# Four changes of order in the tree stage of an audio tower: last scores ahead of the matches, next rows turned behind the slots, next pair's signs inside the places, carry-over behind the picks

## The chip, the cores and the metric
The kernel runs on one core of a Trainium2 chip. The metric is the device time of one execution in microseconds; the median of three runs counts.

## What is computed
Four stages over a batch of 8 sequences: a convolution of 16 taps (750 rows become 735), attention, a tree-shaped feed-forward layer, a state-space scan and a layer of eight experts, each on normalised rows and added back. The change lies in the tree stage. Cut to it, the reference is:

```
h = conv(x); h = h + attention(layernorm(h))
flat = layernorm(h).reshape(B * S, 64)
current = 0                                        # the root, per token
for _ in range(8):                                 # 8 levels, 255 nodes
    score = dot(flat, w1s[current]) + b1s[current]
    nodes.append(current); logits.append(score)
    current = current * 2 + (sign(score) + 1) // 2 + 1
weights = gelu(abs(logits))
h = h + sum_i (flat @ w2s[nodes_i] + b2s[nodes_i]) * weights_i
h = h + scan(layernorm(h)); h = h + experts(layernorm(h))
```

## The kernel before, in words
Every engine has its own program, in an order written out by hand; counting semaphores tie them together. The batch is worked on in four pairs of sequences (t = 0 to 3). Rows lie on 105 partitions, with 7 tokens of each sequence on one.

The tree stage decides for each token which of 32 groups of nodes (its path through the first five levels) it belongs to, and writes the token and its weights to a row of `sorted_dram` in which the tokens of a group stand together. Per pair:

- TensorE `rows_turned` (L828, 28 matmul records) turns the normalised rows to channels, ScalarE `rows_out` (L1287) copies them out. TensorE `score` (L846) then scores all 255 nodes in four parts: a0 and b0 for 420 of a sequence's columns, a1 and b1 for the other 315; a are the inner nodes, b the last level. ScalarE `score_out` (L1297) adds the bias.
- VectorE `bit` (L1756) makes the signs of the inner scores, for part 0 and part 1. TensorE `match` (L858) multiplies them by the table of paths, and VectorE `pick` (L1766) keeps those scores whose path matches: a0, b0, a1, b1.
- TensorE `slots` (L868) gathers the kept scores into 12 slots per token, first part 0, then part 1. ScalarE `slots_out` (L1303) copies, TensorE `slots_back` (L876) turns back, and ScalarE `raw_out` (L1313) and `weights` (L1318, L1322) make the scores per token and their GELU.
- VectorE `groups_of` (L1779 "signed", L1781, L1782, L1783 "count") finds the group. TensorE `ranks` (L883, L884) sums over the partitions. VectorE `weight_parts` (L1789 to L1792) splits the weights, `places` (L1799 "upto" to L1811 "past", L1812 "jump" to L1817 "row") computes the row number of each of the 14 token columns, and `carry_on` (L1822 to L1826) brings the counters of the groups forward to the next pair.
- GpSimd scatters the 14 columns with one indirect DMA each (L537), once "row" of the pair is there.

VectorE goes through the `step`s with a wait for each result before the next instruction. TensorE's score b1 of the next pair waits for "past", whose input lies in its bank; the matches wait for their sign and for the copied scores. In pair 0 VectorE also normalises the last pair (`variance` L1744, which waits for ScalarE's `square` L1280, and `normal` L1749), and GpSimd computes its root (L519).

When all 56 scatters have landed, SyncE loads the sorted tokens (L452, `sorted_dram` to `front`), and the tile loop begins: 80 tiles of 128 sorted tokens, with the node weights of one group each. The scan and the experts follow.

Of the kernel before, what the change touches and what calls it, by code (L numbers as in the profile page):

```python
# [188 lines left out]
def program(nc, x, conv_r, conv_i, phase, att_k, att_q, att_v, att_r, att_bk, att_bq, att_c, head_mask, ident, tree_1, tree_2, tree_b2,  # L189
            tree_b, tree_s, path, sel_w, tri, tree_n, ssm_a, ssm_b, ssm_c, ssm_dt, ssm_bd, ssm_d, sel_d, sel_y,  # L190
            moe_r, moe_1, moe_b1, moe_2, moe_b2, sel_e, out):
    with ExitStack() as ctx:
# [494 lines left out]
        def _(pe):  # L687
# [212 lines left out]
            for t in range(B // 2):  # L900
                more = t < last_pair
                slots(t, 0)
                if more:
                    rows_turned(t + 1)
                slots(t, 1)
                slots_back(t)
                if more:
                    score(t + 1, "a0")
                    score(t + 1, "a1")
                ranks(t)  # L910
                if more:
                    score(t + 1, "b0")
                    for name in ("a0", "b0", "a1"):
                        match(t + 1, name)
                    score(t + 1, "b1")
                    match(t + 1, "b1")
            pe.wait_ge(t_tab, TABLE.index("group") + 1)
            pe.transpose(ps[0:1, banks(last_pair)["z"], 0:NT], col[0:NT, 1:2], idm[0:NT, 0:NT]).then_inc(t_rank, 1)

# [293 lines left out]
        def _(act):  # L1213
# [68 lines left out]
            def rows_out(t):  # L1282

                at = banks(t)["x"]
                act.wait_ge(t_turn, t + 1)
                for m, (lo, hi) in enumerate(TREE_COLS):
                    act.activation(xt[:, t % 2, lo:hi], ps[:, at + m, 0:hi - lo], ACT.Copy).then_inc(t_xt, 1)  # L1287
# [53 lines left out]
                score_out(0, name)  # L1341
            for t in range(B // 2):
                slots_out(t, 0)
                if t < B // 2 - 1:
                    rows_out(t + 1)
                slots_out(t, 1)
                raw_out(t)
                weights(t)
                if t == 0:
                    square(B // 2 - 1)  # L1350
                if t < B // 2 - 1:
                    for name in SCORES:
                        score_out(t + 1, name)
# [228 lines left out]
        def _(dve):  # L1582
# [211 lines left out]
            def places(t):  # L1794

                u, v = t % 2, (t + 1) % 2
                rank = ps[0:P, banks(t)["y"], 0:PRE * GB].rearrange("p (g i) -> p g i", g=PRE)
                dve.wait_ge(t_rank, t + 1)
                step(t, "upto", dve.tensor_copy(total[:, 1:PRE + 1], rank[:, :, SPAN]))  # L1799
                step(t, "own", dve.tensor_tensor(own, total[:, 1:PRE + 1], total[:, 0:PRE], ALU.subtract))  # L1800
                step(t, "seen", dve.tensor_tensor(seen[:, v, :], seen[:, u, :], own, ALU.add))
                step(t, "round", dve.tensor_scalar(cnti, seen[:, v, :], float(TILE - 1), None, ALU.add))
                step(t, "page_int", dve.tensor_scalar(cnti, cnti, 7, None, ALU.logical_shift_right))
                step(t, "pages", dve.tensor_copy(pages[:, v, :], cnti))
                step(t, "new", dve.tensor_tensor(new, pages[:, v, :], pages[:, u, :], ALU.subtract))
                step(t, "carry", dve.tensor_tensor(new[:, 0:1], new[:, 0:1], ends[:, t - 1, PRE - 1:PRE] if t else none, ALU.add))
                step(t, "end", dve.tensor_tensor_scan(ends[:, t, :], new, new, 0.0, ALU.add, ALU.max))
                step(t, "shift", dve.tensor_tensor(shift, ends[:, t, :], pages[:, v, :], ALU.subtract))
                step(t, "step", dve.scalar_tensor_tensor(step_, shift, float(TILE), offset[:, u, :], ALU.mult, ALU.subtract))
                step(t, "edge", dve.tensor_tensor(edge, total[:, 0:PRE], edge0, ALU.add))  # L1810
                step(t, "past", dve.tensor_tensor(past, rank[:, :, 0:SPAN], per_group(edge), ALU.subtract))  # L1811
                step(t, "jump", dve.scalar_tensor_tensor(jump, past, 0.0, per_group(step_), ALU.is_ge, ALU.mult))  # L1812
                step(t, "jumped", dve.tensor_tensor(past, past, jump, ALU.add))
                step(t, "placed", dve.tensor_tensor(past, past, per_group(lift), ALU.add))
                step(t, "mine", dve.tensor_tensor(past, past, hot[:, :, 0:SPAN], ALU.mult))
                step(t, "place", dve.tensor_reduce(place, past.rearrange("p g i -> p i g"), AX, ALU.add))
                step(t, "row", dve.tensor_copy(sli[:, SPAN * t:SPAN * t + SPAN], place))  # L1817
# [58 lines left out]
            for t in range(B // 2):  # L1876
                groups_of(t)
                if t == 0:
                    variance(last_pair)
                weight_parts(t)  # L1880
                places(t)
                if t < last_pair:
                    carry_on(t)
                if t == 0:
                    normal(last_pair)
                if t < last_pair:
                    for m in range(2):
                        bit(t + 1, m)
                    for name in PICKS:
                        pick(t + 1, name)  # L1890
            page_table()

            def product(t, p, groups):
# [349 lines left out]
```

## Time and profile before
| what | us |
|---|---|
| median of three runs (732.68 to 738.64) | 733.13 |
| the profiled execution | 729.79 |
| its span, first to last instruction | 727.5 |

The span is what the rows of the trace cover; the profiled execution takes a little more around it. TensorE is busy for 519.8 us of the span, VectorE for 510.1, ScalarE for 294.7 and GpSimd for 372.9. The tree stage lies between about 145 and 260 us from the start of the span. In the timeline one row is a run of equal instructions of one engine: its start, the time from its start to its end, line, operation, tiles and number. The square bracket holds the idle time of the engine ahead of it and what ended that. TensorE's float32 matmuls stand in the trace as two records each.

### The profile page before, as it was taken

To read this page: it belongs to the slowest core of one execution; us is meant where nothing else is said; L and a number is where in the kernel's file an instruction comes from. 1 tells how busy PE (TensorE), PEld (TensorE's weight loads), DVE (VectorE), ACT (ScalarE), POOL (GpSimd) and SP (SyncE) were. 2 spreads that over 40 slices of the span, in tenths; PEclk is the share of its full clock that TensorE was granted. 3 is DMA by queue.
4 is the path that set the end of the run, shared out by engine and by line. 5 is a ranking of instruction groups with operands and counts; after the bars stand their busy time and mean duration, and the time that the engine had idled before them with its cause. 6 is when DMAs were issued, how large, how long until landed. Compare 5 with 4: busy or idle time off the path is not lost.

```text
span 727.5 us, 11131 instructions
## 1 busy us (share of the span) xinstructions
PE 519.8 (71%) x3843; PEld 299.0 (41%) x3843; DVE 510.1 (70%) x762; ACT 294.7 (41%) x596; POOL 372.9 (51%) x306
## 2 busy tenths in 40 slices
PE   4996488683454039999986568577678757788986
PEld 2554377541121028888863212222223222244432
DVE  4234557777756328888986598799998889756553
ACT  1222332541231026666745354364364443345442
POOL 3013412225556620002777899887787796755230
PEclk9998698786776559999997597797796675599998
DMA  7221675000000083003213211001001000000001
GB/s 169 65 73 52 227 246 154 0 1 15 17 23 22 23 162 61 0 0 84 44 35 88 56 31 27 23 10 34 21 6 36 22 1 1 0 1 1 22 22 41
DMA packets 42967, 34.82 MB, mean 48 GB/s; under 512 B 29474, under 2 KB 37990, under 8 KB 42929
## 3 DMA queue, kind: packets, MB, share of 16 engines
q1 hardware_dynamic: 37904, 26.74, 14.3%
q0 software_dynamic: 5024, 7.59, 4.1%
q8 instruction: 22, 0.36, 0.2%
q14 instruction: 17, 0.13, 0.1%
HBM read 19.23 MB, written 11.07 MB: 42 GB/s over the span
## 4 chain that ended last, share of the span: by engine, by line
PE 42%; DVE 25%; POOL 14%; issue 12%; ACT 4%; DMA 2%; SPq 0%; DVEq 0%; POOLq 0%; ACTq 0%
PE ps L955 6%; PE ps L699 5%; PE ps L938 4%; POOL front L559 4%; DVE rear L2087 3%; POOL rear L659 3%; PE ps L1148 2%; PE ps L1088 2%; PE ps L1179 2%; PE ps L1097 2%; POOL sorted_dram L537 2%; DVE front L2087 2%; DVE rear L2047 2%; PE ps L868 2%; DVE front L2111 1%
## 5 line engine op out<-in xcount | busy, mean ns | idle before, releaser
L1097 PE MATMUL ps<-front,mid 96*128 96x512 bf16 (+1 forms) x256 | 74.4, 404 | 55.4 <-DVE rear L2047 36.7
L559 POOL DMA_INDIRECT front<-y_dram,sli x56 | 63.0, 1125 | 95.8 <-DMA y_dram<-front 80.6
L1902 DVE TENSOR_TENSOR mid<-ps,mid 128x768 f32<-128x768 f32 x80 | 72.6, 949 | 22.5 <-PE ps L938 22.4
L659 POOL TENSOR_TENSOR rear<-rear 128x736 f32<-128x736 f32 x43 | 77.8, 1815 | 17.9 <-PE ps L1088 11.5
L537 POOL DMA_INDIRECT sorted_dram<-rows,sli x56 | 55.7, 994 | 38.2 <-issue 15.8
L2087 DVE TENSOR_TENSOR_SCAN rear<-ps,rear 128x736 f32<-128x736 f32 x43 | 72.0, 1679 | 1.6 <-issue 1.1
L1515 ACT ACTIVATE ps<-ps,mid 128x736 f32<-128x736 f32 x64 | 54.3, 849 | 46.4 <-PE ps L1097 46.2
L1097 PEld LDWEIGHTS ps<-front,mid 96*128 96x128 bf16 x256 | 23.0, 111 | 107.6 <-issue 71.8
L955 PE MATMUL ps<-mid 128*64 128x128 f32 x960 | 60.8, 277 | 0.0
L2047 DVE TENSOR_TENSOR rear<-ps,rear 128x736 f32<-128x736 f32 x53 | 48.8, 921 | 11.9 <-PE ps L1097 8.8
L955 PEld LDWEIGHTS ps<-mid 128*64 128x64 f32 x960 | 53.1, 139 | 0.0
L2111 DVE TENSOR_TENSOR front<-front,ps 128x736 f32<-128x736 f32 x32 | 29.5, 921 | 32.8 <-PE ps L1163 23.4
L699 PE MATMUL ps<-mid,front 128*64 128x368 f32 (+1 forms) x256 | 41.8, 485 | 10.5 <-DMA mid<-in_x 10.5
L659 POOL TENSOR_TENSOR rear<-front,rear 128x736 f32<-128x736 f32 x21 | 38.1, 1814 | 10.0 <-PE ps L1088 5.2
L1561 ACT ACTIVATE front<-ps,mid 128x736 f32<-128x736 f32 x32 | 27.9, 871 | 31.9 <-PE ps L1148 31.9
L938 PE MATMUL ps<-mid,selw 108*128 108x128 bf16 x480 | 35.7, 226 | 5.8 <-issue 2.8
L1088 PE MATMUL ps<-rear,mid 128*32 128x368 f32 x256 | 36.5, 653 | 0.0
L1148 PE MATMUL ps<-front 64*128 64x368 f32 x128 | 36.1, 517 | 0.0
L2087 DVE TENSOR_TENSOR_SCAN front<-ps,rear 128x736 f32<-128x736 f32 x21 | 35.3, 1680 | 1.1 <-POOL rear L644 0.6
L1897 DVE COPY mid<-rear 128x416 f32 x80 | 26.9, 378 | 13.0 <-PE ps L955 11.6
L938 PEld LDWEIGHTS ps<-mid,selw 108*128 108x128 bf16 x480 | 28.6, 101 | 13.2 <-issue 13.2
L1297 ACT ACTIVATE mid<-ps,tb 128x840 f32<-128x840 f32 (+1 forms) x16 | 13.6, 870 | 47.0 <-PE ps L846 47.0
(316 smaller groups left out, 1133.2 us busy)
## 6 DMA issues: line engine op xcount, KB each, us to landing
rear<-in_tree SPq DMA_DIRECT2D x1, 6144.0 KB, 20.1
front<-rear SPq DMA_DIRECT2D x36, 92.0 KB, 2.1
sorted_dram<-rear POOLq DMA_DIRECT2D x1, 3280.0 KB, 14.1
front<-sorted_dram SPq DMA_DIRECT2D x3, 984.0 KB, 10.6
mid<-in_x SPq DMA_DIRECT2D x8, 187.5 KB, 4.1
mid<-in_x SPq DMA_DIRECT2D x8, 187.2 KB, 4.6
xi_dram<-xn SPq DMA_DIRECT2D x8, 183.8 KB, 2.1
front<-xi_dram SPq DMA_DIRECT2D x8, 183.8 KB, 3.0
```

The costliest lines, as they stand in the source:

```text
L537: pool.indirect_dma_start(out=sorted_dram[:, :], out_offset=bass.IndirectOffsetOnAxis(ap=sli[:, i:i + 1], axis=0), in_=rows[:, i, :], in_o ...
L559: pool.indirect_dma_start(out=yg[:, i, :], out_offset=None, in_=y_dram[0:TILE * STORE_AT[i // SPAN + 1], :], in_offset=bass.IndirectOffset ...
L659: pool.tensor_tensor(hc[:, n % 4, :], hs_of(n), crep[:, n // 8 % 2, :], ALU.mult).then_inc(hc_pool, 1)
L699: last = pe.matmul(ps[D * r:D * r + D, 2 * (q % 2) + m, 0:hi - lo], weff[:, k * D:(k + 1) * D], xw[:, 2 * (q % 2) + r, 2 * k + lo:2 * k + ...
L938: last = pe.matmul(ps[:, 2 * i + c // 4, (c % 4) * TILE:(c % 4 + 1) * TILE], selw[:, c * 128:(c + 1) * 128], wt[:, 2 * p + i, :], start=Tr ...
L955: last = pe.matmul(ps[D * i:D * i + D, 4 + p, 0:TILE], gw[:, 2 * p + i, c * D:(c + 1) * D], zz[:, 2 * p + i, c * TILE:(c + 1) * TILE], sta ...
L1088: last = pe.matmul(ps[at:at + 32, 6, 0:HALF], sely[:, 24 - 8 * (g % 4):56 - 8 * (g % 4)], hc[:, n % 4, m * HALF:(m + 1) * HALF], start=Fal ...
L1097: last = pe.matmul(wide_ps[:, base + lo:base + hi], sel, stk[q % 2][:, lane // 4, k * SW + lo:k * SW + hi], start=True, stop=True)
L1515: act.activation(decay(n), decay(n), ACT.Exp, scale=asc[:, ORDER[k] % 8:ORDER[k] % 8 + 1]).then_inc(da_act, 1)
L1902: dve.tensor_tensor(zz[:, 2 * p + i, :].rearrange("p (c t) -> p c t", c=CH), ps[:, 2 * i:2 * i + 2, :].rearrange("p a c -> p (a c)")[:, 0: ...
L2047: dve.tensor_tensor(xdb[:, n % 2, :], wide_ps[:, drop:drop + SW], brep[:, n // 8 % 2, :], ALU.mult).then_inc(xdb_vec, 1)
L2087: dve.tensor_tensor_scan(hs_of(n), decay(n), xdb[:, n % 2, :], 0.0, ALU.mult, ALU.add).then_inc(scan_vec, 1)
```

## The change
Four moves, no instruction added or removed:

- TensorE: `rows_turned` of the next pair goes from between the two `slots` to behind `slots_back`; ScalarE's `rows_out` follows it, from between the two `slots_out` to behind `weights`.
- TensorE: `score` b1 of the next pair goes ahead of all four `match`.
- VectorE: `places` is cut behind "past". The two `bit` of the next pair stand at the cut, and the rest ("jump" to "row") is the new `rows_placed`.
- VectorE: `carry_on`, and in pair 0 `normal` of the last pair, go from ahead of the signs to behind the picks.

```
--- before.py
+++ after.py
@@ -900,20 +900,18 @@
             for t in range(B // 2):
                 more = t < last_pair
                 slots(t, 0)
-                if more:
-                    rows_turned(t + 1)
                 slots(t, 1)
                 slots_back(t)
                 if more:
+                    rows_turned(t + 1)
                     score(t + 1, "a0")
                     score(t + 1, "a1")
                 ranks(t)
                 if more:
                     score(t + 1, "b0")
-                    for name in ("a0", "b0", "a1"):
+                    score(t + 1, "b1")
+                    for name in PICKS:
                         match(t + 1, name)
-                    score(t + 1, "b1")
-                    match(t + 1, "b1")
             pe.wait_ge(t_tab, TABLE.index("group") + 1)
             pe.transpose(ps[0:1, banks(last_pair)["z"], 0:NT], col[0:NT, 1:2], idm[0:NT, 0:NT]).then_inc(t_rank, 1)
 
@@ -1341,11 +1339,11 @@
                 score_out(0, name)
             for t in range(B // 2):
                 slots_out(t, 0)
-                if t < B // 2 - 1:
-                    rows_out(t + 1)
                 slots_out(t, 1)
                 raw_out(t)
                 weights(t)
+                if t < B // 2 - 1:
+                    rows_out(t + 1)
                 if t == 0:
                     square(B // 2 - 1)
                 if t < B // 2 - 1:
@@ -1809,6 +1807,9 @@
                 step(t, "step", dve.scalar_tensor_tensor(step_, shift, float(TILE), offset[:, u, :], ALU.mult, ALU.subtract))
                 step(t, "edge", dve.tensor_tensor(edge, total[:, 0:PRE], edge0, ALU.add))
                 step(t, "past", dve.tensor_tensor(past, rank[:, :, 0:SPAN], per_group(edge), ALU.subtract))
+
+            def rows_placed(t):
+
                 step(t, "jump", dve.scalar_tensor_tensor(jump, past, 0.0, per_group(step_), ALU.is_ge, ALU.mult))
                 step(t, "jumped", dve.tensor_tensor(past, past, jump, ALU.add))
                 step(t, "placed", dve.tensor_tensor(past, past, per_group(lift), ALU.add))
@@ -1880,14 +1881,15 @@
                 weight_parts(t)
                 places(t)
                 if t < last_pair:
+                    for m in range(2):
+                        bit(t + 1, m)
+                rows_placed(t)
+                if t < last_pair:
+                    for name in PICKS:
+                        pick(t + 1, name)
                     carry_on(t)
                 if t == 0:
                     normal(last_pair)
-                if t < last_pair:
-                    for m in range(2):
-                        bit(t + 1, m)
-                    for name in PICKS:
-                        pick(t + 1, name)
             page_table()
 
             def product(t, p, groups):
```

VectorE from "past" of pair 1 to "signed" of pair 2, before: L1811 is "past", L1812 to L1817 are "jump" to "row", L1822 to L1826 carry_on, L1756 the signs, L1766 the picks. The rows in the middle stand in front of the signs.

```order
L1816 TENSOR_REDUCE mid<-mid 105x14
L1817 CAST sli<-mid 105x14
L1822 TENSOR_TENSOR mid<-mid 105x32
L1823 TENSOR_TENSOR mid<-mid 105x32
L1824 TENSOR_TENSOR mid<-mid 105x32
L1825 SCALAR_TENSOR_TENSOR mid<-mid 105x32
L1826 SCALAR_TENSOR_TENSOR mid<-mid 105x32
L1756 TENSOR_SCALAR mid<-mid 128x840
L1756 TENSOR_SCALAR mid<-mid 128x2x315
L1766 SCALAR_TENSOR_TENSOR mid<-ps,mid 128x840 x2
L1766 SCALAR_TENSOR_TENSOR mid<-ps,mid 128x2x315 x2
L1779 SCALAR_TENSOR_TENSOR mid<-mid,num 105x70
```

The same place now (the lines down to the moved code are two fewer here): L1809 is "past", L1754 the signs, L1813 to L1818 "jump" to "row", L1764 the picks.

```order
L1809 TENSOR_TENSOR mid<-ps,mid 105x448
L1754 TENSOR_SCALAR mid<-mid 128x840
L1754 TENSOR_SCALAR mid<-mid 128x2x315
L1813 SCALAR_TENSOR_TENSOR mid<-mid 105x448
L1814 TENSOR_TENSOR mid<-mid 105x448
L1815 TENSOR_TENSOR mid<-mid 105x448
L1816 TENSOR_TENSOR mid<-mid 105x448
L1817 TENSOR_REDUCE mid<-mid 105x14
L1818 CAST sli<-mid 105x14
L1764 SCALAR_TENSOR_TENSOR mid<-ps,mid 128x840 x2
L1764 SCALAR_TENSOR_TENSOR mid<-ps,mid 128x2x315 x2
```

The two signs follow "past" directly, and the picks follow "row"; the five steps of carry_on (now L1823 to L1827) come behind the picks, ahead of the next "signed".

TensorE in the same stretch, before: L883 and L884 are the ranks, L846 scores, L858 matches, L868 slots, L828 rows_turned, L876 slots_back.

```order
L884 MATMUL ps<-mid,trs 105x480
L846 MATMUL ps<-mid,w1t 128x420 x2
L858 MATMUL ps<-mid,pth 128x420 x4
L858 MATMUL ps<-mid,pth 128x315 x2
L846 MATMUL ps<-mid,w1t 128x315 x2
L858 MATMUL ps<-mid,pth 128x315 x2
L868 MATMUL ps<-mid,slw 32x420 x4
L828 MATMUL ps<-idm,rows 64x105 x14
L868 MATMUL ps<-mid,slw 32x315 x4
L876 MATMUL ps<-idm,mid 105x128 x4
L846 MATMUL ps<-mid,w1t 128x420 x2
```

And now; the line numbers of these functions are the same:

```order
L884 MATMUL ps<-mid,trs 105x480
L846 MATMUL ps<-mid,w1t 128x420 x2
L846 MATMUL ps<-mid,w1t 128x315 x2
L858 MATMUL ps<-mid,pth 128x420 x4
L858 MATMUL ps<-mid,pth 128x315 x4
L868 MATMUL ps<-mid,slw 32x420 x4
L868 MATMUL ps<-mid,slw 32x315 x4
L876 MATMUL ps<-idm,mid 105x128 x4
L828 MATMUL ps<-idm,rows 64x105 x14
L846 MATMUL ps<-mid,w1t 128x420 x2
```

Score b1 (128x315 x2) stands right behind b0, so that the matches follow each other without it. The 14 matmuls of L828 left the place between the two slots and stand behind slots_back, and with that ahead of the scores a0 and a1 and the ranks behind those.

## Rows read from the trace of the kernel before
**Rows 1.** Chain that ended last, 150 to 275: start us, us, what
```profile
241.97 0.96 POOL sorted_dram L537
...
260.67 3.54 DMA front<-sorted_dram
```

**Rows 2.** Line L537, all scatters: duration ns min/median/max, first and last start
```profile
L537 POOL DMA_INDIRECT sorted_dram<-rows,sli x56: 952/956/1682, 171.7 to 258.4; - x56
```

**Rows 3.** Timeline, GpSimd's scatters: start us, us, what, idle before <-releaser
```profile
171.72 1.12 POOL L537 DMA_INDIRECT sorted_dram<-rows,sli  x1 [6.22 <-DVE mid L1825]
...
189.09 0.95 POOL L537 DMA_INDIRECT sorted_dram<-rows,sli  x1 [0.30 <-issue]
...
195.94 1.06 POOL L537 DMA_INDIRECT sorted_dram<-rows,sli  x1 [5.89 <-DVE mid L1824]
...
220.64 1.06 POOL L537 DMA_INDIRECT sorted_dram<-rows,sli  x1 [7.11 <-DVE mid L1824]
```

**Rows 4.** Timeline, VectorE, pair 1 to pair 2
```profile
184.29 0.23 DVE L1779 SCALAR_TENSOR_TENSOR mid<-mid,num 105x70 f32<-105x70 f32 x1 [4.93 <-ACT mid L1313]
...
187.98 0.19 DVE L1799 COPY mid<-ps 105x32 f32<-105x32 f32 x1
...
191.36 0.62 DVE L1812 SCALAR_TENSOR_TENSOR mid<-mid 105x448 f32<-105x448 f32 x1
...
195.15 0.19 DVE L1822 TENSOR_TENSOR mid<-mid 105x32 f32<-105x32 f32 x1
...
196.29 1.00 DVE L1756 TENSOR_SCALAR mid<-mid 128x840 bf16<-128x840 f32 x2
...
197.86 2.69 DVE L1766 SCALAR_TENSOR_TENSOR mid<-ps,mid 128x840 f32<-128x840 f32 x3 [0.57 <-PE ps L858]
...
209.03 0.23 DVE L1779 SCALAR_TENSOR_TENSOR mid<-mid,num 105x70 f32<-105x70 f32 x1 [6.11 <-ACT mid L1313]
```

**Rows 5.** Timeline, TensorE and ScalarE, pair 1 to pair 2, first slots of pair 1
```profile
178.43 1.60 PE L868 MATMUL ps<-mid,slw 128*32 128x420 f32 x8
...
186.69 0.41 PE L883 MATMUL ps<-mid,trs 105*105 105x480 bf16 x1 [1.41 <-DVE mid L1783]
...
196.94 2.10 PE L858 MATMUL ps<-mid,pth 128*128 128x420 bf16 x6 [8.74 <-DVE mid L1756]
...
198.98 1.42 PE L846 MATMUL ps<-mid,w1t 64*128 64x315 f32 x4
...
201.99 2.78 PE L868 MATMUL ps<-mid,slw 128*32 128x420 f32 x8
...
204.71 1.48 PE L828 MATMUL ps<-idm,rows 105*64 105x105 f32 x28
...
206.12 1.25 PE L868 MATMUL ps<-mid,slw 128*32 128x315 f32 x8
...
206.23 0.84 ACT L1287 ACTIVATE mid<-ps 128x420 f32<-128x420 f32 x2 [0.89 <-PE ps L828]
...
208.51 1.51 PE L846 MATMUL ps<-mid,w1t 64*128 64x420 f32 x8
```

**Rows 6.** Timeline, pair 0 on VectorE and ScalarE, and the last pair's start
```profile
152.04 2.48 DVE L1766 SCALAR_TENSOR_TENSOR mid<-ps,mid 128x840 f32<-128x840 f32 x3 [0.16 <-PE ps L858]
...
158.98 0.23 DVE L1779 SCALAR_TENSOR_TENSOR mid<-mid,num 105x70 f32<-105x70 f32 x1 [1.35 <-ACT mid L1313]
...
159.60 0.93 ACT L1280 ACTIVATE sq<-xc 105x896 f32<-105x896 f32 x1
...
161.36 1.09 DVE L1744 TENSOR_REDUCE vs<-sq 105x14 f32<-105x896 f32 x1
...
230.29 0.23 DVE L1779 SCALAR_TENSOR_TENSOR mid<-mid,num 105x70 f32<-105x70 f32 x1 [2.96 <-ACT mid L1313]
```

**Rows 7.** Windows: us, busy us of PE, PEld, DVE, ACT, POOL, clock, DMA
```profile
205.00:210.00 5.00, 4.47 (x48) 2.53 (x42) 0.91 (x3) 2.93 (x9) 3.78 (x5) 1.00 0.10 28
230.00:235.00 5.00, 1.04 (x2) 0.26 (x2) 4.29 (x13) 0.95 (x4) 3.90 (x4) 0.67 0.08 21
```

More of the change, by code:

```diff
@@ L902, in _ @@
                 slots(t, 0)
-                if more:
-                    rows_turned(t + 1)
                 slots(t, 1)
@@ L907, in _ @@
                 if more:
+                    rows_turned(t + 1)
                     score(t + 1, "a0")
@@ L912, in _ @@
                     score(t + 1, "b0")
-                    for name in ("a0", "b0", "a1"):
+                    score(t + 1, "b1")
+                    for name in PICKS:
                         match(t + 1, name)
-                    score(t + 1, "b1")
-                    match(t + 1, "b1")
             pe.wait_ge(t_tab, TABLE.index("group") + 1)
@@ L1343, in _ @@
                 slots_out(t, 0)
-                if t < B // 2 - 1:
-                    rows_out(t + 1)
                 slots_out(t, 1)
@@ L1348, in _ @@
                 weights(t)
+                if t < B // 2 - 1:
+                    rows_out(t + 1)
                 if t == 0:
@@ L1811, in places, with rows_placed @@
                 step(t, "past", dve.tensor_tensor(past, rank[:, :, 0:SPAN], per_group(edge), ALU.subtract))
+            def rows_placed(t):
                 step(t, "jump", dve.scalar_tensor_tensor(jump, past, 0.0, per_group(step_), ALU.is_ge, ALU.mult))
@@ L1882, in _ @@
                 if t < last_pair:
+                    for m in range(2):
+                        bit(t + 1, m)
+                rows_placed(t)
+                if t < last_pair:
+                    for name in PICKS:
+                        pick(t + 1, name)
                     carry_on(t)
@@ L1885, in _ @@
                     normal(last_pair)
[L1886 to L1890, printed above, removed]
             page_table()
```

## The prediction
> **What bounds the kernel now.** I read the chain of waits first. It ends this stage on GpSimd: the last pair's scatters start at 241.97, and the load of the sorted tokens stands behind the last of them, at 260.67 [rows 1]. Nothing of the tile loop can begin before that load, and the loop does not feel how the scatters came to be late. So what the change is worth is the distance by which the last scatter moves.
>
> Then the scatters by line and in order of time. One takes 0.956 us in the median [rows 2], with 0.30 of "issue" ahead of the next [rows 3], so 14 of them take at least 14 x 0.96 + 13 x 0.30 = 17.3 us, and 17.6 from one pair's first to the next pair's. The first scatters of the pairs stand at 171.72, 195.94, 220.64 and 241.97 [rows 1, 3]: pitches of 24.2, 24.7 and 21.3. GpSimd therefore idles ahead of each pair (5.89 and 7.11 us [rows 3]), waiting for VectorE's row numbers. The bound is the chain that makes these numbers, not GpSimd; GpSimd is next.
>
> Last, one pair of that chain, from its "signed" (L1779) at 184.29 to the next at 209.03 [rows 4]: 24.74 us. VectorE computes to the end of "past" ("jump" follows at 191.36) and on to "row", does the five small steps of carry_on from 195.15 until 196.29, the two sign instructions (1.00), and only then can TensorE match. VectorE picks from 197.86 on, and sat idle 6.11 us ahead of the next "signed" [rows 4]. In that hole TensorE does score b1 (198.98), slots 0 (201.99 to 204.77), rows_turned (204.71) and slots 1 (206.12) one after the other [rows 5].
>
> **The change, part by part, for pair 1 to pair 2.** Call the start of "signed" S.
> Signs ahead of "jump": two instructions, 1.00 [rows 4], move from behind "row" to in front of it. "row", and with it the scatters, comes 1.00 + 0.03 later after S; the chain through the picks keeps the same sum.
> Carry-over behind the picks: 196.29 - 195.15 = 1.14 leaves the path (five steps). Its cover is VectorE's wait for slots, back-turn and copy, 209.03 - 206.12 = 2.91 from the start of slots 1 [rows 4, 5]; without that cover it would cost the 1.14 again.
> Score b1 ahead of the matches: TensorE waits for "past" and queues three matches behind that wait. They could not start sooner anyway, since the first sign comes 0.6 after "past". Score b1 (1.42 [rows 5]), then six matches at 2.10 us [rows 5], then the last two: some 4.2 us after "past", against 1.03 for the signs, 195.15 - 191.36 = 3.79 from "jump" to "row" and 2.7 for three picks until the last pick wants its own. So picks run without a wait: 2.69 for three [rows 4], some 3.5 for four (the fourth is one of the two with 630 elements).
> Rows turned behind slots_back: slots 1 no longer stands behind 28 matmul records, 206.12 - 204.71 = 1.41 [rows 5]. But now ranks stand behind them: slots_back lets the scores begin at 208.51 [rows 5], S - 0.5, and there rows_turned now takes 1.41 to S + 0.9, ScalarE's two copies 0.84 [rows 5] to S + 1.8, scores a0 and a1 1.51 [rows 5] to S + 3.4, the two rank matmuls (0.41 for the first [rows 5], 0.6 for both) to S + 4.05. "upto" started at 187.98, S + 3.69 [rows 4]. So a new wait of about 0.37 on VectorE; this operation order is in no row, so I bound it: 0 if the copies overlap better, and up to 4.1 if TensorE ran all of it at its lower clock (below).
> Sum: "row" is done at S + 10.82 (195.11 - 184.29) + 1.03 + 0.37 = S + 12.22. Two picks (1.87, two thirds of 2.69 and a little) and 0.15 to TensorE put slots 0 at S + 14.28, where it stood at S + 17.70. Slots 0 took 2.72 until rows_turned in this pair and 1.60 in the pair before [rows 5], at the two levels of the granted clock, 1.2 and 2.4 GHz. It was 1.00 from 205 to 210, and 0.67 on average from 230 to 235, where TensorE had paused only for the few us between the last slots and the ranks [rows 7]. Ahead of slots 0 TensorE will pause some 2.5 us, so I take the slow 2.72. Then slots 1 at S + 17.0, and the next S at + 2.91: a period of 19.91 instead of 24.74. At the full clock slots 1 waits for pick b1 instead (S + 15.76 + 0.15) and the period is 18.82.
>
> **Pair 0.** Here slots 1 stood behind rows_turned too, though the picks were done at 152.04 + 2.48 = 154.52 [rows 6]. Without its 1.41 "signed" moves from 158.98 by as much as VectorE idled ahead of it, 1.35 [rows 6], to about 157.65. The variance step at 161.36 waits for ScalarE's square (0.93 [rows 6]), which now stands behind rows_out: 157.15 (S - 0.5), 1.41 for rows_turned, 0.84, 0.93 and 0.1 between them give 160.43, so variance moves by 0.93 and not by 1.33. First scatter: 171.72 - 0.93 + 1.03 = 171.82. "row" is done 0.83 (195.94 - 195.11) to 0.94 ahead of it, at 170.88. Slots 0 at 170.92 + 1.87 + 0.15 = 172.95, slots 1 at 175.67, next S at 178.58 (it was 184.29).
>
> **All pairs.** S is 157.65, 178.58, 198.49, 218.40. Scatters start at S + 11.65 + 1.03 + 0.37 = S + 13.05 in pairs 1 and 2 (11.65 is 195.94 - 184.29): 191.63 and 211.54. The last pair has no signs and no next rows, so there it is S + 11.68 (241.97 - 230.29 [rows 1, 6]): 230.08. GpSimd is free at 190.4 (the first 14 took 18.3, until 189.09 + 0.95 [rows 3]), 209.5 and about 230.0, so it is just in time. (209.5 and 230.0 are the starts before plus 17.9 and 18.5: 17.6, and what single longer scatters added.) The last pair starts at 230.1 instead of 241.97: 11.9 us less. The profiled execution took 729.79 around its span of 727.5; so 717.9. The three runs had a median of 733.13, 3.3 above the profiled one, and shifted by the same 11.9 that is 721.2.
>
> A rule of the Trainium skill speaks against it ("SBUF — State Buffer", "Who interferes with whom"): a VectorE copy or tensor_scalar in a two-port mode and a GpSimd instruction exclude each other, whoever is second waits. The longest scatter here took 1.682 against 0.956 [rows 2], so the trace leaves room for it. VectorE now works beside scatters nearly all the time; by the rule each pair's two sign instructions could stretch one scatter by 0.7, some 2 us over three pairs. In the forecast GpSimd's slack of up to 2 us ahead of pairs 1 and 2 takes that in; where GpSimd is the bound (rival 1) it would leave 12.4 saved instead of 14.4.
>
> **The rivals.**
> 1. TensorE is back at 2.4 GHz when slots 0 begins, and GpSimd becomes the bound. S is 157.65, 177.48, 196.30, 215.12; "row" would allow 226.8, but GpSimd is free only at about 227.5. Saved 14.4: 715.4 in the profile, 718.7 as a median. For it: the clock was full again for slots 0 in the pair before [rows 5]. With a GpSimd that never idles after 171.82 the floor is 171.82 + 18.6 + 2 x 17.9 = 226.2, saved 15.8. Against it: scatters stretched beyond 0.96.
> 2. TensorE stays at 1.2 GHz through slots 1 and slots_back as well. Doubling TensorE's part of the 2.91 (1.25 [rows 5] and the 0.6 or 0.7 of slots_back) adds 1.9 per pair: S is 157.65, 180.5, 202.3, 224.2, last scatters from 235.9, saved 6.1, a median of 727.0. Against it: 1.00 granted from 205 to 210, in which slots 1 and the scores ran [rows 5, 7].
> 3. Slower than before: TensorE never leaves 1.2 GHz, and the queue ahead of the ranks decides. Rows turned 2.8, copies 0.84, scores 3.0, ranks 1.2 put "upto" at S + 7.8 instead of S + 3.69, 4.1 more in each pair, on top of rival 2: S is 157.65, 183.2, 208.8, 234.4, last scatters from 246.1, 4.1 later than now, a median of 737.2. It decides from a mean period of 23.8 on (the present one, (230.29 - 158.98) / 3 [rows 6]). Against it stand 1.00 in the windows [rows 7].
> 4. The change does nothing where it counts: a wait on ScalarE or a bank that I overlooked holds slots 0 as late as now. Then signs ahead of "row" alone act, +1.0, and rows_turned gives back 1.3 once: 733. Nothing in the rows speaks for it.
>
> **How the numbers follow.** Forecast 0.44, rival 1 0.37, rival 2 0.13, rival 3 0.03, rival 4 0.03. A difference of 1% (7.3 us) is about what can be told from none. The forecast and rival 1 are faster by more than that (1.6% and 2.0%), and so is half of rival 2's spread: 0.88. Within 1%: the other half, rival 4 and most of rival 3, 0.10. Slower by over 1%: 0.02. The range reaches from 715.5 (rival 1 at the floor, 717.3, less the runs' own spread) to 727.0 (rival 2). The likeliest is 721.
>
> **What the profile after would show.** The signs (L1756 before) start right behind "past", and the first matches while "jump" to "row" still run; four picks without a gap; 2 to 4 us of idle ahead of "signed" with carry_on inside that stretch; "upto" behind the ranks by a few tenths; first scatters near 171.8, 191.6, 211.5 and 230.1, with GpSimd idle under 1.5 us ahead of each pair. Wrong would be: slots 0 later than S + 15, a wait of over 1 us ahead of "upto", scatters of over 1.1 us on average, or a tile loop that takes longer than now from its first load to its end.

## The result, and the profile after

| | before | after |
|---|---|---|
| median of four runs, us | 732.9 | 724.23 |
| ratio of after to before | | 0.9855, 95% interval 0.981 to 0.990 |
| profiled execution, us | 729.79 | 723.12 |
| its span, us | 727.5 | 721.0 |
| first load of the sorted tokens, from the span's start | 260.67 | 248.83 |
| start of the first to start of the last scan instruction on VectorE ("scan stage") | 221.0 | 226.4 |

The changed kernel is faster by 1.5%, some 8.7 to 10.6 us: the first is the difference of the medians, the second is 732.9 x 0.0145. (The ratio is not formed from the medians, and it leaves out executions that fell in a slower state of the chip, so the two can differ.) The spans of the two profiles alone say 6.5 us, while the load that opens the tile loop comes 11.84 us earlier. So there are two questions: is the tree stage shorter by what was forecast and for the reasons given, and where do the 5.3 us between 11.8 and 6.5 go?

The chain of waits of the changed kernel, 150 to 275, answers to [rows 1]:

```profile
211.20 0.96 POOL sorted_dram L537
...
228.54 0.73 POOL sorted_dram L537
229.27 0.77 issue
230.04 0.96 POOL sorted_dram L537
...
246.48 2.33 DMA sorted_dram<-rows,sli
248.83 3.63 DMA front<-sorted_dram
```

The last pair's scatters start at 230.04, where 230.08 was forecast. From 211.20 on this view puts GpSimd itself on the chain, with "issue" of 0.77 between the third pair's scatters and the fourth's. That is how the view attributes it; the row numbers tell another story. Here is "row" of the last pair, before and after, and before also the scatter behind it:

```profile
240.97 0.17 DVE L1817 CAST sli<-mid 105x14 int32<-105x14 f32 x1
241.97 0.96 POOL L537 DMA_INDIRECT sorted_dram<-rows,sli  x1 [3.12 <-DVE sli L1817]
...
229.05 0.17 DVE L1818 CAST sli<-mid 105x14 int32<-105x14 f32 x1
```

Both times the scatter starts 0.82 us behind the end of "row" (241.15 to 241.97, 229.22 to 230.04), though GpSimd had idled 3.12 us before the change and was busy until 229.50 after it. Its own next scatter could have started at 229.80, with the usual 0.30 of "issue" (an estimate from these rows). So VectorE's chain still sets the last pair's start, and GpSimd would have set it only 0.24 us earlier.

GpSimd's scatters in order of time, against [rows 3]: start, duration, and the idle time ahead of each.

```profile
171.36 1.12 POOL L537 DMA_INDIRECT sorted_dram<-rows,sli  x1 [7.12 <-DVE sli L1818]
...
191.00 0.96 POOL L537 DMA_INDIRECT sorted_dram<-rows,sli  x1 [0.54 <-issue]
...
211.20 0.96 POOL L537 DMA_INDIRECT sorted_dram<-rows,sli  x1 [1.81 <-DVE sli L1818]
...
220.01 1.52 POOL L537 DMA_INDIRECT sorted_dram<-rows,sli  x1 [0.30 <-issue]
...
230.04 0.96 POOL L537 DMA_INDIRECT sorted_dram<-rows,sli  x1 [0.54 <-issue]
```

Ahead of the pairs GpSimd idles 0.54, 1.81 and 0.54 us, where it idled 5.89, 7.11 and 3.12. One or two scatters in each of the first three pairs take about 1.5 us, none in the last.

VectorE from "signed" of pair 1 to "signed" of pair 2, against [rows 4]; L1797 is "upto", L1809 "past", L1754 the signs, L1813 "jump", L1818 "row", L1764 the picks, L1823 carry_on, L1777 "signed":

```profile
177.97 0.23 DVE L1777 SCALAR_TENSOR_TENSOR mid<-mid,num 105x70 f32<-105x70 f32 x1 [1.99 <-ACT mid L1311]
...
182.04 0.19 DVE L1797 COPY mid<-ps 105x32 f32<-105x32 f32 x1 [0.41 <-PE ps L884]
...
184.80 0.63 DVE L1809 TENSOR_TENSOR mid<-ps,mid 105x448 f32<-105x448 f32 x1
...
185.46 1.06 DVE L1754 TENSOR_SCALAR mid<-mid 128x840 bf16<-128x840 f32 x2
...
186.44 0.61 DVE L1813 SCALAR_TENSOR_TENSOR mid<-mid 105x448 f32<-105x448 f32 x1
...
190.00 0.17 DVE L1818 CAST sli<-mid 105x14 int32<-105x14 f32 x1
190.21 3.42 DVE L1764 SCALAR_TENSOR_TENSOR mid<-ps,mid 128x840 f32<-128x840 f32 x4
...
193.54 0.20 DVE L1823 TENSOR_TENSOR mid<-mid 105x32 f32<-105x32 f32 x1
...
198.16 0.23 DVE L1777 SCALAR_TENSOR_TENSOR mid<-mid,num 105x70 f32<-105x70 f32 x1 [3.52 <-ACT mid L1311]
```

The period is 20.19 us instead of 24.74. The signs stand right behind "past". The four picks are one row of 3.42 us without a gap; before the change the fourth had waited 1.55 for its match:

```profile
202.10 0.82 DVE L1766 SCALAR_TENSOR_TENSOR mid<-ps,mid 128x630 f32<-128x630 f32 x1 [1.55 <-PE ps L858]
```

carry_on starts at 193.54 inside a stretch in which VectorE waits another 3.52 afterwards. "upto" waits 0.41 for the ranks (the release by L884 is in its bracket).

TensorE and ScalarE in the same stretch, against [rows 5]:

```profile
185.48 0.80 PE L846 MATMUL ps<-mid,w1t 64*128 64x315 f32 x4 [2.64 <-DVE mid L1809]
...
186.21 1.48 PE L858 MATMUL ps<-mid,pth 128*128 128x420 bf16 x8
...
192.24 3.76 PE L868 MATMUL ps<-mid,slw 128*32 128x420 f32 x16 [4.54 <-DVE mid L1764]
...
196.52 1.13 PE L876 MATMUL ps<-idm,mid 128*105 128x128 f32 x4 [0.53 <-ACT mid L1301]
...
197.58 1.48 PE L828 MATMUL ps<-idm,rows 105*64 105x105 f32 x28
...
199.11 0.84 ACT L1285 ACTIVATE mid<-ps 128x420 f32<-128x420 f32 x2 [0.30 <-PE ps L828]
...
200.00 1.51 PE L846 MATMUL ps<-mid,w1t 64*128 64x420 f32 x8 [0.94 <-ACT mid L1285]
...
201.45 0.41 PE L883 MATMUL ps<-mid,trs 105*105 105x480 bf16 x1
```

Score b1 and the eight match records are over at 187.7, while "jump" to "row" run until 190.17. TensorE then idles 4.54 us, and both slots in one row take 3.76 us (granted clock 0.50 from 192 to 197, where it was 1.00 from 183 to 188), and slots_back takes 1.13 instead of 0.69.

Pair 0, against [rows 6]: all slots in one row, "signed", ScalarE's square and the variance that waits 0.39 for it.

```profile
152.95 2.70 PE L868 MATMUL ps<-mid,slw 128*32 128x420 f32 x16 [0.18 <-DVE mid L1764]
...
157.37 0.22 DVE L1777 SCALAR_TENSOR_TENSOR mid<-mid,num 105x70 f32<-105x70 f32 x1
...
159.05 0.95 ACT L1278 ACTIVATE sq<-xc 105x896 f32<-105x896 f32 x1
...
160.10 1.09 DVE L1742 TENSOR_REDUCE vs<-sq 105x14 f32<-105x896 f32 x1 [0.39 <-ACT sq L1278]
```

### The profile page after: what moved, and what is told of

Read it like the earlier page. It is cut to its first block, busy times and chain, and to the rows that moved or that the text cites. A ratio compares the mean times of both kernels' runs of the same rounds, so it can differ in the third digit from the quotient of the medians.

```text
span 721.0 us, 11134 instructions
## 1 busy us (share of the span) xinstructions
PE 524.5 (73%) x3843; PEld 302.0 (42%) x3843; DVE 510.2 (71%) x762; ACT 295.2 (41%) x596; POOL 373.0 (52%) x306
## 4 chain that ended last, share of the span: by engine, by line
PE 42%; DVE 22%; POOL 16%; issue 12%; ACT 4%; DMA 2%; SPq 0%; DVEq 0%; POOLq 0%; ACTq 0%
PE ps L953 6%; PE ps L699 5%; PE ps L936 4%; POOL sorted_dram L537 4%; POOL front L559 4%; POOL rear L659 4%; DVE rear L2089 3%; PE ps L1095 3%; PE ps L1086 2%; PE ps L1146 2%; PE ps L1177 2%; DVE front L2089 2%; DVE rear L2049 2%; PE ps L868 1%; DVE front L2113 1%
## 5 line engine op out<-in xcount | busy, mean ns | idle before, releaser
L1095 PE MATMUL ps<-front,mid 96*128 96x512 bf16 (+1 forms) x256 | 77.7, 421 | 55.9 <-DVE rear L2049 37.6
L537 POOL DMA_INDIRECT sorted_dram<-rows,sli x56 | 57.4, 1024 | 25.9 <-issue 16.9
L1095 PEld LDWEIGHTS ps<-front,mid 96*128 96x128 bf16 x256 | 24.7, 116 | 109.7 <-issue 74.9
L924 PE MATMUL ps<-idb,mid 128*108 128x128 bf16 x80 | 16.5, 228 | 22.6 <-ACT mid L1359 22.6
## 6 DMA issues: line engine op xcount, KB each, us to landing
front<-sorted_dram SPq DMA_DIRECT2D x3, 984.0 KB, 10.7
```

The lines of the kernel that those rows point to most:

```text
L537: pool.indirect_dma_start(out=sorted_dram[:, :], out_offset=bass.IndirectOffsetOnAxis(ap=sli[:, i:i + 1], axis=0), in_=rows[:, i, :], in_o ...
L1095: last = pe.matmul(wide_ps[:, base + lo:base + hi], sel, stk[q % 2][:, lane // 4, k * SW + lo:k * SW + hi], start=True, stop=True)
```

## The experiments

The first slots of pair 0 start anywhere from 152.95 to 156.06 us in these profiles, so what lies ahead of the tree stage already differs by 3 us. Below, therefore, the tree stage is read from the start of pair 0's first slots to the first load of sorted tokens: 260.67 - 153.12 = 107.55 before, 248.83 - 152.95 = 95.88 after, 11.7 less.

**Where do the 5.3 us go?** Two windows of each kernel, from the first weight copy of the tile loop to the first scan, and from there to the end of the last: us, then busy us of PE, PEld, DVE, ACT, POOL, granted clock, DMA share. Before:

```profile
244.80:411.60 166.80, 126.32 (x1754) 106.56 (x1754) 114.07 (x184) 85.89 (x262) 68.01 (x63) 0.85 0.27 59
...
411.60:634.30 222.70, 158.94 (x725) 57.78 (x723) 202.46 (x178) 105.56 (x157) 182.40 (x114) 0.72 0.08 18
```

After:

```profile
232.90:399.20 166.30, 125.43 (x1754) 105.80 (x1754) 113.95 (x184) 85.99 (x262) 67.78 (x63) 0.85 0.28 59
...
399.20:627.30 228.10, 164.64 (x725) 60.88 (x723) 203.38 (x178) 105.60 (x157) 181.04 (x114) 0.70 0.08 17
```

The tile loop is 0.5 us shorter, and what follows the last scan 0.5 us longer. The scan stage has the same 725 matmul records; TensorE is busy for 5.7 us more with them, and the stage is 5.4 longer. Four runs, each with three rounds of timing, were to tell three theories apart: chance (A), the place of the stage in time (B) and something left behind by the new order (C).

The first is the kernel before, unchanged.

> The kernel before, unchanged, profiled once more. The scan stage (first to last TENSOR_TENSOR_SCAN on VectorE) took 221.0 us in its first profile and 226.4 in that of the changed kernel, while the first load of sorted tokens came 11.8 us earlier (260.67 to 248.83). Theory A (chance: the granted clock of TensorE falls differently in each execution): the scan stage comes out anywhere from 220 to 227 us here, with the load at 260.7 +- 0.5. Theory B (place: the stage's length follows from when it starts) and theory C (the changed order leaves something behind): 221.0 +- 0.5 again.

Load at 261.62, 0.4 later than the range given, tree stage 107.58, scan stage 222.6:

```profile
412.50:636.80 224.30, 161.90 (x725) 58.82 (x723) 204.27 (x178) 105.69 (x157) 181.60 (x114) 0.71 0.08 18
```

The stage behind the scan differs more, from the end of the last scan to the end of the span, first in the first profile, then in this one:

```profile
634.30:727.50 93.20, 78.95 (x493) 36.97 (x491) 50.07 (x98) 39.58 (x56) 34.07 (x34) 0.96 0.05 17
...
636.80:735.50 98.70, 84.40 (x493) 39.12 (x491) 50.15 (x98) 39.68 (x56) 34.07 (x34) 0.90 0.05 16
```

This is the same kernel, and 5.5 of the 8.0 us by which its two spans differ lie here. The stage takes 98.7 us in two profiles of later versions as well (u2 and v2), and 93.2 to 95.2 in the other eleven.

The second is the changed kernel, unchanged.

> The changed kernel, unchanged, profiled once more. Theory A: the scan stage takes anything from 220 to 227 us, load at 248.8 +- 0.5. Theories B and C: 226.4 +- 0.5 again.

Load at 253.11, where 248.8 was expected, as the first slots came 2.06 us later and the tree stage took 2.2 us longer (taken up below); tree stage 98.10, scan stage 224.0, ratio 0.9848 (0.978 to 0.992):

```profile
404.10:629.80 225.70, 161.52 (x725) 58.79 (x723) 203.05 (x178) 105.65 (x157) 182.38 (x114) 0.71 0.08 18
```

The third and fourth hold the last scatter by two and four root operations:

```
                 for i in range(SPAN * t, SPAN * t + SPAN):
+                    if i == BT - 1:
+                        for d in range(2):                      # 4 in x4
+                            pool.tensor_tensor(rs[:, :, :], rs[:, :, :], power[:, :, :], ALU.pow).then_inc(held, 1)
+                            pool.wait_ge(held, d + 1)
```

> The changed kernel with two root operations on GpSimd (2.62 us each in the profile) ahead of its very last scatter, which hold the tile loop and all behind it by about 5.4 us: load at 254.2. Theory A: the timed median rises by 5.4 on average (to about 729), the scan stage anywhere from 220 to 227. Theory B: the stage takes another length than 226.4, the same in each execution, and the median rises by 5.4 plus that difference. Theory C: scan stage 226.4, median +5.4.

Load at 254.63, scan stage 224.0, median 732.15, which is 3 more than theory A had:

```profile
405.60:631.20 225.60, 161.41 (x725) 58.73 (x723) 203.03 (x178) 105.62 (x157) 182.41 (x114) 0.71 0.08 18
```

> As x3, with four root operations: load at 259.6, within 1.1 us of where the kernel before has it. Theory A: median +10.8, to about 735, scan stage anywhere from 220 to 227. Theory B: the scan stage starts nearly where it starts before the change and takes 221, so the median is that of the kernel before within 1.5 us (about 731.5). Theory C: scan stage 226.4, median 735.

Load at 263.53 instead of 259.6 (first slots 1.9 later, and again the longer tree stage), scan stage 224.3, median 735.69:

```profile
414.40:640.40 226.00, 161.82 (x725) 58.85 (x723) 203.09 (x178) 105.70 (x157) 182.43 (x115) 0.73 0.08 18
```

C falls in the form that it was given, a fixed 226.4: the unchanged new order has 226.4, 224.0 and (v3 below) 222.4, the old one 221.0 and 222.6. A difference of a us or so between the orders can't be told from so few. B falls in its form too: with the load only 2.9 us later than before, x4 has neither 221 nor the median of the kernel before; it is 735.69 against 732.2 of the kernel before beside it, with ten executions. (C would have given x4's median too, but not its stage.) A stage that hangs on its start by less than a us would look like chance here, and isn't ruled out.

A fits: over all fourteen profiles of this study the stage lies between 221.0 and 226.4, in no order by its start or by kernel, and the mean of the timed runs follows the hold: 723.5 (x2), 730.9 (x3) and 734.7 (x4) for 0, 5.3 and 10.7 us, the holds read from the last pair's first scatter to the load. The first step is 7.4 for a hold of 5.3, which is within the scatter of x2's four executions (721.0 to 725.9) and x3's ten (726.1 to 736.0); the two together are 11.2. The time of a single execution goes with the granted clock: the 35 executions of the kernel before that were taken beside these runs went from 730.0 to 740.0 us, with a mean clock of 0.812 for the shortest and 0.793 for the longest, correlation -0.92. So in the first pair of profiles the old kernel had its shortest scan stage and the new one its longest.

**Which of the four moves is worth what?** Four runs undo one each, with one execution each, the profiled one. The first puts rows_turned, and rows_out in the same way, between the two slots again:

```
                 slots(t, 0)
+                if more:
+                    rows_turned(t + 1)
                 slots(t, 1)
                 slots_back(t)
                 if more:
-                    rows_turned(t + 1)
                     score(t + 1, "a0")
```

> The changed kernel with one move undone: rows_turned on TensorE and rows_out on ScalarE stand between the two slots again. Read at the first load of the sorted tokens, 248.83 in the changed kernel. My theory: slots 1 stands behind 1.4 us again in each of three pairs, less the wait of 0.4 ahead of 'upto' that goes, so about +1.0 per pair and +1.3 in pair 0: load at 252.5 to 253.5. Rival (GpSimd bounds the pairs, the chain has slack): load at 249.5 or earlier.

Load at 253.95 from first slots at 154.59: 99.36, that is 3.5 more than 95.88. In pairs 1 and 2 GpSimd idles 2.47 us ahead of its scatters instead of 0.54 and 1.81. With the load moved to the start of the first profile this is 252.3, so my theory, just below its range of 252.5 to 253.5.

```
-                    score(t + 1, "b1")
-                    for name in PICKS:
+                    for name in ("a0", "b0", "a1"):
                         match(t + 1, name)
+                    score(t + 1, "b1")
+                    match(t + 1, "b1")
```

> The changed kernel with score b1 back behind the matches a0, b0 and a1. My theory: the signs now come 3.8 us ahead of the end of 'row', so the fourth match is done some 5.6 us after 'past' where its pick wants it 7.5 us after: load at 248.8 +- 0.4, the move is worth nothing by itself. Rival (the fourth pick waits 1.5 us again as before the change): load at 252 to 253.5.

Load at 249.01 from 153.18: 95.83. Nothing lost, as my theory had it.

```
-                if t < last_pair:
-                    for m in range(2):
-                        bit(t + 1, m)
                 rows_placed(t)
                 if t < last_pair:
+                    for m in range(2):
+                        bit(t + 1, m)
                     for name in PICKS:
```

> The changed kernel with the two signs back behind 'row'. My theory: picks wait for the first match, 0.54 us more per pair after the signs, while every pair's scatters start 1.03 us earlier relative to 'signed'; in the last pair, which has no signs, only the first counts: load at 249.5 to 250.5. Rival (scatters bound by GpSimd throughout, so the earlier first scatter counts): load at 247.8 to 248.4.

Load at 251.06, but from first slots at 156.06: 95.00, 0.9 less than with the signs early. The rival had the size of it, but not the cause: GpSimd idles 0.30, 1.15 and 1.81 us ahead of the pairs, so it bounds pair 1 alone, and the last pair starts 0.82 us behind "row" as ever. The run's TensorE rows around the slots of pair 2, where the first row is score b1, the second all matches and the third all slots:

```profile
188.11 1.42 PE L846 MATMUL ps<-mid,w1t 64*128 64x315 f32 x4 [2.65 <-DVE mid L1809]
192.54 2.63 PE L858 MATMUL ps<-mid,pth 128*128 128x420 bf16 x8 [3.01 <-DVE mid L1754]
195.49 2.97 PE L868 MATMUL ps<-mid,slw 128*32 128x420 f32 x16 [0.31 <-DVE mid L1764]
```

The matches wait for the late signs, but they run into the slots after a pause of 0.31 us instead of 4.54, and the slots take 2.97 instead of 3.76. In v2 below, which has the signs late too, the pauses are 0.31 as well and the slots take 2.70, 3.24 and 3.65. A late start doesn't explain it: w1 below starts at 155.99 with the signs early, and its slots take 3.75. But the length of the pause alone doesn't either: in u2 the pauses right ahead of the slots were 1.24, 1.97 and 2.37, and the slots took 3.75 or 3.76. So these profiles show that with early signs more of the slots runs at the lower clock; which part of its work or idle time brings it about stays open.

The last one:

```
                 rows_placed(t)
                 if t < last_pair:
-                    for name in PICKS:
-                        pick(t + 1, name)
                     carry_on(t)
                 if t == 0:
                     normal(last_pair)
+                if t < last_pair:
+                    for name in PICKS:
+                        pick(t + 1, name)
```

> The changed kernel with carry_on, and normal in pair 0, back ahead of the picks. My theory: they lie on the chain again, 1.14 per pair and 1.09 once: load at 252.5 to 253.5. Rival (GpSimd has the bound): load at 249.5 or earlier.

Load at 252.67 from 153.33: 99.34, 3.5 more. My theory; GpSimd's idle of 4.06, 3.13 and 1.80 ahead of the pairs shows that it holds nothing back. That it isn't the full 4.5 (3 x 1.14 and 1.09) comes from TensorE: the first period grows by 2.4 us, but the other two by 0.57 each, mainly since slots_back ran at 0.69 there instead of 1.13 and 1.18; here pair 2:

```profile
200.34 0.69 PE L876 MATMUL ps<-idm,mid 128*105 128x128 f32 x4 [0.53 <-ACT mid L1301]
```

The two that count are the rows turned and the carry-over, 3.5 each. The other two lose nothing when undone alone, yet 11.7 - 7.0 = 4.7 us are left. Before the change the last pick waited for score b1 behind the matches, and all picks for the signs; with either in its new place the picks run in one row or nearly so. That the two stand in for each other would explain the 4.7 us and agrees with u2 and u3; undoing both at once wasn't tried, so it isn't shown.

**The changed kernel's own loss.** x2's tree stage took 98.10. Its TensorE rows in pair 2, slots_back, rows_turned, scores a0 and a1, and the first rank, and VectorE's "upto":

```profile
198.74 1.18 PE L876 MATMUL ps<-idm,mid 128*105 128x128 f32 x4 [0.53 <-ACT mid L1301]
199.86 2.72 PE L828 MATMUL ps<-idm,rows 105*64 105x105 f32 x28
203.52 2.82 PE L846 MATMUL ps<-mid,w1t 64*128 64x420 f32 x8 [0.95 <-ACT mid L1285]
206.27 0.60 PE L883 MATMUL ps<-mid,trs 105*105 105x480 bf16 x1
...
207.18 0.19 DVE L1797 COPY mid<-ps 105x32 f32<-105x32 f32 x1 [3.09 <-PE ps L884]
```

The granted clock was 0.50 over the window from 200 to 205 (1.00 in the first profile), so rows_turned took 2.72 instead of 1.48 and the two scores 2.82 instead of 1.51, and the ranks, queued behind both, came at 206.27: "upto" 6.7 us after "signed" at 200.44, instead of 4.0. Two other profiles, x4 and v3 below, show the same at the same place. In the mean of the five profiles with this order (the holds of x3 and x4 taken off) the tree stage takes 97.1 us, that is 10.4 less than before the change and not 11.7, and near the 10.6 that the ratio of the timed executions gives. Two versions put the ranks ahead of the scores:

```
                     rows_turned(t + 1)
-                    score(t + 1, "a0")
-                    score(t + 1, "a1")
                 ranks(t)
                 if more:
+                    score(t + 1, "a0")
+                    score(t + 1, "a1")
...
                 raw_out(t)
+                if t == 0:
+                    square(B // 2 - 1)
                 weights(t)
                 if t < B // 2 - 1:
                     rows_out(t + 1)
-                if t == 0:
-                    square(B // 2 - 1)
```

> The changed kernel with two more moves: TensorE's ranks stand ahead of the scores a0 and a1 (behind rows_turned), and in pair 0 ScalarE's square stands ahead of the weights. Read from the first slots of pair 0 to the first load of sorted tokens, which took 95.88 us in the first profile of the changed kernel and 98.10 in its second, where TensorE was at 1.2 GHz from the slots to the scores of one pair and 'upto' came 2.7 us later. Theory 1 (the queue ahead of the ranks is on the chain): the waits of 0.35 to 0.41 ahead of 'upto' and 0.39 ahead of variance are gone, GpSimd takes part of it as the next bound; 94.8 to 95.3, and no value near 98. Rival (GpSimd is the bound, or the scores now hold the signs): 95.9 or more. In the timed median the difference to the changed kernel is about 1 us, within what it can tell.

Load at 247.40 from 153.36: 94.04, 1.8 less than 95.88 and 0.8 less than expected; "upto" stands 3.7 us after "signed" in pairs 1 to 3, and 4.7 in pair 0 with its variance, where it was 5.0. These waits make 1.0 of the 1.8 us. Most of the rest lies in the last pair, where the slots took 3.53 and slots_back 0.69 instead of 3.76 and 1.18, and that can be the clock of one execution. Median 722.7, ratio 0.9849 (0.980 to 0.989).

> As v1, and the two signs back behind 'row' (u3 took 95.00 us from first slots to load, less than the changed kernel's 95.88, with slots at 2.70 to 3.36 us for all 16 instead of 3.76, since TensorE goes from the matches into the slots nearly without a pause). Theory 1: u3's gain and that of the ranks add up as far as GpSimd allows: 93.3 to 94.3. Rival (u3 was a lucky execution of the clock): 94.8 to 96.

Load at 248.01 from 153.94: 94.07. That lies in the range of theory 1, but v1 alone reached it too, so the two gains don't add up: with the ranks ahead, the place of the signs made no difference in these two profiles. Median 722.93, ratio 0.9839 (0.979 to 0.989).

> The changed kernel again, on the same chip as v1 and v2, for their comparison. By chance of TensorE's clock: first slots to load 95.9 or up to 98.1; scan stage anywhere from 221 to 227; timed median 722 to 725.

Load at 252.84 from 154.95: 97.89. Median 724.98, ratio 0.9845 (0.979 to 0.990), all on the same chip as v1 and v2. The tree stage of v1 is 1.8 to 4.1 us shorter in its one profile than in those of the changed kernel. The medians are 2.0 to 2.3 us apart, but the ratios differ by 0.001 at most and their intervals overlap nearly whole. So that v1 beats the changed kernel is seen in one profile of the stage, and not in the time.

One more run was to show v1 where the changed kernel had its long way:

```
             attention_added(last_pair)
+            for d in range(6):
+                dve.memset(jump, 0.0).then_inc(tset, 1)
+                dve.wait_ge(tset, 12 + d)
             bit(0, 1)
```

> v1 (ranks ahead of the scores) with six memsets on VectorE ahead of pair 0's second sign, which move the whole tree stage back by 1.5 to 2 us, to a first slots at about 155. Of the five profiles with the changed kernel's order, the two whose slots began at 152.95 and 153.44 took the short way, and the three that began at 154.87 to 155.01 had TensorE at 1.2 GHz from the slots to the scores of pair 2, 'upto' 6.7 us after 'signed' there and first slots to load at 97.9 to 98.1. Theory 1 (the loss is the ranks' place in the queue): with the ranks ahead 'upto' stands 3.7 us after 'signed' in every pair, and first slots to load take 94 to 95.8 even from 155 on. Rival (slots, turns and copies at 1.2 GHz cost it by themselves): 96.5 or more. If this execution starts elsewhere than 154.5 to 155.5 it doesn't tell.

Its first slots came at 155.99, so by its own condition it doesn't tell. The tree stage took 94.25, and TensorE was back at full clock for rows_turned:

```profile
194.35 3.75 PE L868 MATMUL ps<-mid,slw 128*32 128x420 f32 x16 [3.91 <-DVE mid L1764]
198.63 0.97 PE L876 MATMUL ps<-idm,mid 128*105 128x128 f32 x4 [0.53 <-ACT mid L1301]
199.53 1.48 PE L828 MATMUL ps<-idm,rows 105*64 105x105 f32 x28
202.52 0.41 PE L883 MATMUL ps<-mid,trs 105*105 105x480 bf16 x1 [1.50 <-DVE mid L1781]
```

Whether the ranks' new place alone would have saved the 2.2 us of the long way stays open.

## Why the prediction held, and the steps that missed

The forecast was 721.2 from 11.9 us saved; measured were 724.23 and 8.7 to 10.6 us. The tree stage gave 11.7 where the execution took the short way of the first profile, and 9.5 to 9.7 where it took the long one. That the last scatters came within 0.04 us of the forecast is partly luck: "signed" of pair 0 and the period after it came 0.6 us early, and the next two periods 0.6 us late.

- *What bounds.* Right: the load moved by 11.84, and what lies behind it shows no fixed loss, only a scatter of its own.
- *Carry-over behind the picks, 1.14 per pair and normal once.* Right: undoing it costs 3.5. The full 4.5 isn't reached, as TensorE's slots_back then runs at 0.69 instead of 1.13 in pair 2.
- *Rows turned, 1.41 less and a wait of 0.37.* Right in the short way: waits of 0.41 and 0.35 in the two pairs, and undoing the move costs 3.5 in all. In the long way the second wait is 3.09.
- *Score b1 ahead costs nothing, picks run without a wait.* Right (3.42 us in a row). That the move by itself also gains nothing was not said; the sum took the wait of the fourth pick, 1.55, as removed, and u2, which loses nothing, agrees with the early signs removing it too.
- *Signs ahead of "jump": the chain keeps the same sum.* A step that missed. They bring the matches 3.8 us forward, and TensorE pauses for 4.54 us ahead of the slots. I had put the pause at 2.5, though my own terms (matches over 4.2 us behind "past", slots 0 at S + 14.28) give 3.0. They were also times at the lower clock, but score b1 took 0.80 and the matches 1.48, at the full clock (1.00 from 183 to 188). With the signs late the stage took 0.9 us less (u3), so the sum wasn't the same.
- *Slots 0 at the lower clock, 2.72.* Right as a choice, for each of the three pairs. Slots 1 was then at the lower clock too, and slots_back in part, a piece of rival 2. The slots together still took 3.76 and not 3.97, as the two overlap; it is slots_back and what follows it, 2.16 us to "signed" instead of 1.66, that made the period longer: 20.60, 20.19 and 20.26 against 20.93, 19.91 and 19.91.
- *GpSimd just in time for the last pair.* Right: 230.04, with 0.54 idle. VectorE's "row" sets this start all the same, by 0.24 us; it ends 0.82 ahead of the last pair's first scatter in all fourteen profiles. The rule of the Trainium skill ("SBUF — State Buffer", "Who interferes with whom") would have the signs stretch a scatter. Where pair 1's "past" is followed by the signs, the scatter beside them took 0.95 and the next 1.34; of the longest, three (1.45, 1.46 and 1.52) stand beside "count" and the cast behind it, and one (1.49) beside "normal" of the last pair. So the trace has stretched scatters, but not mainly where I had the rule put them. All 56 took 57.4 us, where 56 medians are 53.5: 3.9 more, and 2.2 more in the profile before (55.7). The extra is 1.7 us. The forecast took it as covered, and it was, since "row" sets the last pair's start.
- *Rival 3, the queue ahead of the ranks at 1.2 GHz.* Given 0.03 for all pairs. In one pair it happened in three of five profiles with this order, for 2.0 to 2.2 us: "upto" stood at S + 6.7 there, where the rival had 7.8, after a wait of 3.09. A wait of over 1 us was one of my own signs of being wrong, so in these three executions the step "upto behind the ranks by a few tenths" failed. It was a real mechanism with a chance too small, and it came in one pair instead of all.
- *Not foreseen:* the scatter of the scan stage, 5 us between profiles, and of the stage behind it, another 5. The spans of the first two profiles alone give a gain of 6.5, little more than half of the forecast.

## What to carry to other kernels

Read what a change to one stage does at a mark right behind the stage, from two or more profiles; the span adds the chance of all stages behind it. When an engine's work is pulled forward, look at the pause that it leaves ahead of the next urgent work on that engine, and at the clock of that work. Where a view puts an engine on the chain with "issue", set the start of its next instruction against the end of what it waits for. Two moves that each remove the same wait would be worth it once, and each would look worthless when undone alone.

## What the hardware showed that I had not expected

Stages whose instructions are the same take different times in different executions. The changed kernel, run unchanged three times, had a scan stage of 226.4, 224.0 and 222.4 us, and TensorE was busy for 164.64, 161.52 and 161.88 us with the same 725 records. The kernel before, run unchanged twice, took 93.2 and 98.7 us behind its last scan, with granted clocks of 0.96 and 0.90 and TensorE busy for 78.95 and 84.40 us with the same 493 records. And the tree stage of the changed kernel took one of two ways. From pair 0's first slots to the last pair's first scatter it took 77.1 us where the slots began at 153.0 and 153.4 (the first profile and x3), and 79.2 to 79.4 where they began at 154.9 to 155.0 (x2, x4 and v3). So whether one pair's turns and scores ran at 1.2 or 2.4 GHz went, in these five profiles, with an offset of 1.5 us in the start, which nothing in the program sets. That the start is the cause isn't shown.
